# Attention and expert stage: reciprocal denominators as high and low fp32r rows, denominators in units 0 and 1, four key steps in units 35 to 38

### Which function is being tuned?

```python
# attention of the second layer, from qkv and agg (its 5x5 convolution), 2 x 16 heads of 8 channels
q, k = relu(qkv[..., :8]), relu(qkv[..., 8:16])
v1 = concatenate([v, ones])
kv = einsum('bgnd,bgne->bgde', k, v1)
out = einsum('bgnd,bgde->bgne', q, kv)
out = out[..., :8] / (out[..., 8:] + EPS)
out = conv1x1(out, w_proj) * inv + (bn_beta - bn_mean * inv)
x = x + out
# expert network: 8 experts, two chosen per pixel
t = to_tokens(x); n = (t - mean(t)) / sqrt(var(t) + 1e-5)
probs = softmax(n @ router_w); rw = top2(probs) / sum
out = n + sum over e of combine[e] * (gelu(n @ w1[e] + b1[e]) @ w2[e] + b2[e])
x = t + out
```

### What does the change do?

It has three parts. **Spreads:** the reciprocals of each source are no longer held as fp32 but as two fp32r tiles, a rounded high part and the low remainder; `sel` becomes fp32r, and `cast` issues four fp32r matmuls (high for both chunks, low for both chunks, added in the bank) in place of two fp32 ones. The parts of source 0 lie in the norm's `high` and `parts` tiles, the denominators of source 1 in `fix[1]`. VectorE gets a copy and a subtraction for each source. **Denominators:** DEN becomes 0, and the second denominator step comes ahead of the second half reciprocal. For it all relus run in units 54 to 61 and the key matrices in unit 61. **Keys:** steps 0 to 3 move to units 35 to 38, steps 4 to 15 stand in units 47 to 58. The transposed gates and the key matrices swap banks (7 and 3).

```diff
-        heads, head_of, sel = sb("heads", [128, W]), sb("head_of", [128, HEADS]), sb("sel", [128, 2, 128])
+        heads, head_of, sel = sb("heads", [128, W]), sb("head_of", [128, HEADS]), sb("sel", [128, 2, 128], F32R)
...
-        den, rec = sb("den", [128, CH]), two("rec", [128, CH])
-        rows = den
         fix = two("fix", [128, CH])
+        den = [sb("den", [128, CH]), fix[1]]
+        rows = den[0]
+        rech1, recl1 = sb("rech1", [128, CH], F32R), sb("recl1", [128, CH], F32R)
...
+        rech, recl = [norm.high[0], rech1], [norm.parts[0], recl1]
...
-        hid_bank, moe_bank, turned = lambda n: bank(n % 2), lambda m: bank(2 if m % 2 else 4), bank(3)
+        hid_bank, moe_bank, turned = lambda n: bank(n % 2), lambda m: bank(2 if m % 2 else 4), bank(7)
...
-        kv = lambda b, s: bank(4 if early(b) else 7)[:, s * 256:s * 256 + 129]
+        kv = lambda b, s: bank(4 if early(b) else 3)[:, s * 256:s * 256 + 129]
...
-        keys_from = lambda b: (0, 22)[b] if early(b) else KEYS
+        def key_at(b, i):
+
+            if early(b):
+                u = i - (0, 22)[b]
+                return u if 0 <= u < KVS else None
+            return KEY_SLOTS.index(i) if i in KEY_SLOTS else None
+
...
-        DEN, NUM, CAST, PROJECT, MEANS, CENTRE = 2, 4, 6, 9, 25, 28
-        INVERT, SCALE, LOGITS, TURN_LOGITS, EXP, KEYS, RELU = 36, 40, 43, 46, 49, 47, 58
+        DEN, NUM, CAST, PROJECT, MEANS, CENTRE = 0, 4, 6, 9, 25, 28
+        INVERT, SCALE, LOGITS, TURN_LOGITS, EXP, RELU = 36, 40, 43, 46, 49, 54
+        KEY_SLOTS, KEY_MATRICES = (35, 36, 37, 38) + tuple(range(47, 59)), 61
...
                     if p == 0 and s == 0:
                         pe.wait_ge(den_done, b * 2 + 2)
+                        if b:
+                            pe.wait_ge(gates_act, b * 2)
...
                     if p == 0:
-                        pe.wait_ge(rec_done, (b * 2 + s + 1) * 2)
+                        pe.wait_ge(rec_done, (b * 2 + s + 1) * 4)
...
-                    for r in range(2):
-                        c = 2 * p + r
-                        nc.tensor.matmul(bank(6 + r), sel[on(c % 4), c // 4, :], rec[s][on(c % 4), :], start=True, stop=True).then_inc(cast_pe, 1)
+                    for half in range(2):
+                        values = (rech, recl)[half][s]
+                        for r in range(2):
+                            c = 2 * p + r
+                            last = nc.tensor.matmul(bank(6 + r), sel[on(c % 4), c // 4, :], values[on(c % 4), :],
+                                                    start=(half == 0), stop=(half == 1))
+                    last.then_inc(cast_pe, 2)
...
                     if u == 0 and not early(b):
+                        pe.wait_ge(norm.std_act, norm.at[1] + b - 1 + 2)
+                    if KEY_SLOTS[u] == 47 and not early(b):
                         pe.wait_ge(rows_done, b)
...
                     if u == 0 and not early(b):
-                        pe.wait_ge(exp_in, b)
+                        pe.wait_ge(kv_ready, b)
...
-                    if i < 2:
-                        relu(b, 6 + i)
...
+                setup(nc.vector.tensor_copy(wide(sel), sel32))
...
-                    nc.vector.tensor_scalar(den[:, :], bank(5 + s), eps_a[:, :], None, ALU.add).then_inc(den_done, 1)
+                    nc.vector.tensor_scalar(den[s][:, :], bank(5 + s), eps_a[:, :], None, ALU.add).then_inc(den_done, 1)
...
+                def split_reciprocal(b, s):
                     if b:
                         dve.wait_ge(cast_pe, b * 4 * PAIRS)
...
+                    nc.vector.tensor_copy(rech[s][:, :], den[s][:, :]).then_inc(rec_done, 1)
+                    dve.wait_ge(rec_done, (b * 2 + s) * 4 + 3)
+                    nc.vector.tensor_tensor(recl[s][:, :], den[s][:, :], rech[s][:, :].bitcast(F32), ALU.subtract).then_inc(rec_done, 1)
+                    dve.wait_ge(rec_done, (b * 2 + s) * 4 + 4)
...
                     if i == DEN + 2:
+                        denominator(b, 1)
                         reciprocal(b, 0, 1)
-                        denominator(b, 1)
-                    if i == DEN + 3 or i == DEN + 4:
-                        reciprocal(b, 1, i - DEN - 3)
+                    if i == DEN + 3:
+                        split_reciprocal(b, 0)
+                        reciprocal(b, 1, 0)
+                    if i == DEN + 4:
+                        reciprocal(b, 1, 1)
+                        split_reciprocal(b, 1)
...
-                        if b + 2 < B and i == UNITS - 1:
+                        if b + 2 < B and i == KEY_MATRICES:
                             key_matrices(b + 2)
```

More of the change, by code:

```diff
@@ L1997, in keys @@
                 def keys(b, i):
-                    u = i - keys_from(b)
-                    if 0 <= u < KVS:
-                        turn(b, u)
-                    if 0 < u <= KVS:
-                        products(b, u - 1)
+                    if key_at(b, i) is not None:
+                        turn(b, key_at(b, i))
+                    if key_at(b, i - 1) is not None:
+                        products(b, key_at(b, i - 1))
                 for b in range(-2, B):
```

25 lines of the change are left out of this document (13 added, 12 removed).

### What does the profiler show before the change?

One profiled execution on the slowest core, in us unless ns is written; L12 is line 12 of the kernel. 1 busy time (PEld: TensorE's weight loads), 2 busy tenths in 40 slices (PEclk: granted clock), 3 DMA queues, 4 the chain that ended last, 5 costly groups with the idle time before them and its releaser, 6 DMA issues. The chain is left out here.

```text
span 3372.5 us, 65666 instructions
## 1 busy us (share of the span) xinstructions
PE 2998.9 (89%) x26308; PEld 1662.9 (49%) x26308; DVE 1694.6 (50%) x2317; ACT 1509.2 (45%) x2275; POOL 854.8 (25%) x694
## 2 busy tenths in 40 slices
PE   6796837999999867999996869999999999999989
PEld 1293214555555434656654425546464645546455
DVE  6732865777775321111112255655565646556475
ACT  4423614677776531121213434545454545545434
POOL 3603502444444311111110112121312122121222
PEclk7686758999999868999997889999999999999999
DMA  5626742144444227777766444646455564646344
GB/s 194 240 40 218 296 190 89 75 153 156 156 156 158 107 103 185 216 208 216 207 182 237 125 145 153 233 140 225 148 193 192 176 200 159 216 144 223 108 147 159
DMA packets 233869, 579.30 MB, mean 172 GB/s; under 512 B 38444, under 2 KB 105260, under 8 KB 225068
## 3 DMA queue, kind: packets, MB, share of 16 engines
q1 hardware_dynamic: 233684, 576.88, 51.4%
HBM read 383.86 MB, written 192.94 MB: 171 GB/s over the span
## 5 line engine op out<-in xcount | busy, mean ns | idle before, releaser
L2162 DVE TENSOR_TENSOR d_hid_scaled<-d_hid_scaled,d_gate 128x512 f32<-128x512 f32 x512 | 401.9, 797 | 436.1 <-PE d_ps L1860 265.6
L1860 PE MATMUL d_ps<-d_hid_scaled,d_w 128*128 128x512 f32 x1024 | 524.6, 594 | 4.5 <-DVE d_hid_scaled L2162 4.5
L1558 PE MATMUL c_ps<-c_pad,c_weight 32*32 32x512 f32 x13824 | 474.8, 602 | 28.9 <-ACT c_pad L1510 18.2
L2029 ACT ACTIVATE d_hid_scaled<-d_ps,d_b 128x512 f32<-128x512 f32 x512 | 349.3, 687 | 327.2 <-PE d_ps L1848 320.5
L1558 PEld LDWEIGHTS c_ps<-c_pad,c_weight 32*32 32x32 f32 x13824 | 287.1, 103 | 216.7 <-issue 132.0
L1846 PE MATMUL d_ps<-d_tnh,d_w1h 128*128 128x512 f32 x512 | 318.3, 622 | 19.7 <-ACT d_hid_scaled L2029 19.0
L2114 POOL CAST d_tnh<-d_TN 128x512 fp32r<-128x512 f32 x64 | 47.3, 739 | 856.5 <-PE d_ps L1848 819.3
L1189 PE MATMUL b_ps<-b_hid,b_w2s 128*128 128x512 f32 x512 | 260.4, 593 | 0.0
L1619 DVE COPY c_pad<-c_P 128x1024 f32<-128x1024 f32 x48 | 33.4, 696 | 415.7 <-PE c_ps L1558 380.8
L1510 ACT ACTIVATE c_pad<-c_P 128x1024 f32<-128x1024 f32 x48 | 51.8, 1080 | 393.4 <-PE c_ps L1558 373.6
L1860 PEld LDWEIGHTS d_ps<-d_hid_scaled,d_w 128*128 128x128 f32 x1024 | 194.2, 190 | 51.9 <-DVE d_hid_scaled L2162 5.9
(11 more groups left out here) (259 smaller groups left out, 5520.4 us busy)
## 6 DMA issues: line engine op xcount, KB each, us to landing
d_gate<-scratch_gates SPq DMA_DIRECT2D x256, 512.0 KB, 4.6
scratch_qkv<-b_qkv SPq DMA_DIRECT2D x64, 768.0 KB, 3.5
c_P<-scratch_qkv SPq DMA_DIRECT2D x192, 256.0 KB, 4.6
scratch_agg<-c_out SPq DMA_DIRECT2D x192, 256.0 KB, 4.9
d_buf<-scratch_qkv SPq DMA_DIRECT2D x96, 512.0 KB, 4.0
d_buf<-scratch_agg SPq DMA_DIRECT2D x96, 512.0 KB, 4.0
p_X<-in_x SPq DMA_DIRECT2D x8, 2048.0 KB, 7.4
scratch_s<-p_X SPq DMA_DIRECT2D x8, 2048.0 KB, 6.3
```

The costliest lines, as they stand in the source:

```text
L1558: end = nc.tensor.matmul(ps[on(i), k * QUADS + h, :].rearrange("p (b r w) -> p b r w", b=2, w=HB), weight[k][on(q), 2 * r + x, on(h)], pad ...
L1860: nc.tensor.matmul(moe_bank(n // E), w2[:, e, :], scaled[n % 3][:, :], start=False, stop=(e == E - 1)).then_inc(moe_pe, 1)
L2029: nc.scalar.activation(hid[n % 3][:, :], hid_bank(n), ACT.Gelu, bias=b1[:, n % E:n % E + 1]).then_inc(hid_done, 1)
L2162: nc.vector.tensor_tensor(scaled[n % 3][:, :], hid[n % 3][:, :], gate[k][:, n % 2 * CH:(n % 2 + 1) * CH], ALU.mult).then_inc(scaled_done, 1)
```

### How long did it take before?

| what | us |
|---|---|
| median of 3 runs | 3374.39 |
| lowest, highest run | 3373.03, 3383.49 |
| the profiled execution | 3374.29 |
| its span | 3372.5 |
| PE busy in the span | 2998.9 (89%) |
| DVE, ACT, POOL busy | 1694.6, 1509.2, 854.8 |
| L1908 (the cast's matmuls), mean of one instruction | 0.639 |
| L2190 (half a reciprocal), mean | 1.751 |

### Did it help?

Change in run time: -1.2%.

| | before | after |
|---|---|---|
| median (runs) | 3373.71 (4) | 3334.89 (4) |
| lowest, highest | 3371.76, 3383.49 | 3330.49, 3344.06 |
| the profiled execution, its span | 3374.29, 3372.5 | 3344.06, 3342.3 |

The ratio is 0.988, with a 95% interval from 0.985 to 0.991: 38.8 us faster by the medians. The forecast was 50.5 us (3323.8), the range 3306 to 3347.

What follows compares the result with a forecast made beforehand. TensorE was taken to set the pace, with few gaps. Savings of 16.3 (A), 18.6 (B), 3.6 (C), 3 (D) and 9 (E) sum to 50.5 us off 3374.3, giving 3323.8 us, range 3306 to 3347.

Steps and rivals of the forecast that it cites:

- rival 2: VectorE's chain some 3 us longer a phase (splits slowed beside GpSimd, missed waits), B zero: 3342.4 us, chance 0.13.
- B: Start of a phase, unit 59 to the next third numerators: 3.1 us saved in phases 1 to 6, 18.6 in all.
- A: Casts on TensorE: 0.64 us instead of 1.05 for pairs 1 to 3, less 1.3 given back: 16.3 us saved.
- C: Four key steps in units 35 to 38: gain 0.6 us in phases 0 to 5, 3.6 in all.
- D: TensorE at 1.2 GHz after the 2.30 us gap: half clock avoided in two of three places, 3 us saved.
- E: First image: denominators' order, casts and phase 0's start, with two more relus ahead of the square root: 9 us saved.
- Rivals 1 and 4: 1: a cast's four matmuls do not overlap, 3345.6 us, chance 0.10; 4: slower by the gates' round trip, 3385, chance 0.05.

Runs made afterwards that it cites:

- pool_later: The changed kernel with GpSimd's three operations for an image's third tile held until two units later: 3325.03 us.
- den_late: The changed kernel with the denominators' matmuls back in units 2 and 3 (DEN = 2), VectorE's denominator, reciprocal and split steps two units later too: 3368.94 us.
- key_first: The changed kernel with ScalarE's two key copies of unit 37 issued ahead of the norm's split instead of behind it: 3326.75 us.
- fp32_casts: The changed kernel with the fp32 spreads and reciprocals of before, no splits; keys, relus and denominators as changed: 3338.11 us.

### Why was the prediction right, and where it was off?

Which side, and the time within its range, were right: 38.8 us came for 50.5. The range held because it reached up to rival 2, which has no gain in term B; half of B came. By its own steps:

**A, the spreads.** Right in size: 0.66 us a cast for 0.64, a saving of 0.39 for 0.42, 42 casts, 16.4 for 16.3. That the totals agree is in part luck: the saving of a cast is 1.3 us short over 42 casts, and the 1.3 taken off for numerators of pairs 2 and 3 did not come. The second round begins 0.34 us after the first, not 0.22, and the next unit 0.32 after that, not 0.42. The second weight load begins 0.11 us after the first matmul of its own row group, which is then in flight. The Trainium skill, "TensorE: Matmul & The Clock Gate", Part 3, says that a load overlaps matmuls in flight only where the row group differs (its account of the mechanism also has loads into a background weight buffer pulled ahead). Here a load starts beside a matmul in flight in its own row group, so the "only" does not hold, and the measurement decides.

**B, the start of a phase, was the step that failed.** 8.9 us came (6 x (4.27 - 2.34 - 0.44)) for 18.6. It is short by 1.6 us a phase, 1.5 for 3.1. From unit 59's start to the third numerators it is 35.5 us, where the count gave 34.3: 1.2 us. The other 0.4 is the start of the count, since the 44.5 us of the earlier trace rows is not the shortest form before (44.1, 2887.47 to 2931.59). The term counted VectorE's chain link by link, and the reciprocals and weightings were right. The two splits took 1.14 each for 1.4, 0.5 us less. Wrong was the duration of four scales, taken as 0.6 each from a quiet place. They took 1.71 and 2.37 for two, beside GpSimd, 1.5 more than two quiet pairs of 1.29. pool_later gives 1.33 of it back. One of the two pairs stood just as slow in the trace of before, in a row that was not looked at:

```profile
2365.21 2.37 DVE L2162 TENSOR_TENSOR d_hid_scaled<-d_hid_scaled,d_gate 128x512 f32<-128x512 f32 x2
```

That is rival 2 by its mechanism, at half its size. Rival 2 named the splits as what GpSimd might slow; in this kernel they just miss it, in den_late they do not.

The deeper fault is that A and B were booked as separate gains. The kernel with A left out has the same time. Without splits B would have been 3.25 a phase (186.99 - 183.30 - 0.44), what the forecast had with them; the splits took 1.76 back, and that is 3/4 of what six casts saved.

**C, the early keys.** Forecast +6.4 us between the mean's and the inverse's spread, measured +6.7 (33.3 for 26.6); the wait 1.65 for 1.6, in the unit and behind the instruction named. The gain is 0.44 a phase for 0.6, so 2.6 for 3.6. The forecast let the hole stand as a given; key_first shows that an exchange of two instructions closes it.

**D, the clock.** 3.7 for 3. The long gap is gone. Matmuls at 1.2 GHz are left in two of the six phases: for 0.8 us behind phase 0's gaps of 3.01 and 0.82 (granted clock 0.51 from 1993 to 1997 us), and for 0.6 behind the gaps of 0.73 and 1.11 of one start (0.50 from 2359 to 2361.5). Behind the same two gaps of the other starts there are none. A third phase is 0.2 longer at full clock, by a wait of 1.90 for the value copy where the others have 1.65.

**E, the first image.** 5.0 for 9. The relus cost 2.2 at the first denominators (forecast 1.95), and up to the gates' turn the stretch is 3.8 shorter (forecast 4). But phase 0's start gave 1.2 instead of 5. There the gates come late, VectorE's queue is full behind them, and splits and slow scales count whole:

```profile
1972.33 1.29 DVE L2178 TENSOR_TENSOR d_hid_scaled<-d_hid_scaled,d_gate 128x512 f32<-128x512 f32 x2 [8.60 <-DMA d_gate<-scratch_gates]
...
1984.65 0.43 DVE L2210 CAST d_rech<-d_fix 128x512 fp32r<-128x512 f32 x1
1985.11 1.07 DVE L2212 TENSOR_TENSOR d_recl<-d_fix,d_rech 128x512 fp32r<-128x512 f32 x1
1986.21 3.31 DVE L2178 TENSOR_TENSOR d_hid_scaled<-d_hid_scaled,d_gate 128x512 f32<-128x512 f32 x2
```

Two scales took 3.31. Without the splits this start is 5.9 us shorter (27.7 for 33.6 in fp32_casts).

The five terms as measured, 16.4 + 8.9 + 2.6 + 3.7 + 5.0, are 36.6 of the 37.6; the last 1.0 lies behind the last image's third numerators.

Rivals 1 and 4 did not occur: casts overlap, and no scale waits for gates outside phase 0. The criterion set beforehand, a phase less than 4 us shorter means a wrong step, was met on the right side only just (4.27), and a step was wrong all the same.

### What carries over to other kernels?

When work is taken from the busiest engine by giving another engine something to do first, put both on the chain that ends last and count the difference; here three quarters of what 0.39 us off each of six casts saved in a phase was paid back by two splits that stood ahead of the first of them, and all of it with phase 0's start. If the added step is needed only for later uses, let the first use do without it. Take durations from the place where the instruction will stand, with a look at what GpSimd does at that time. When a change also exchanges two steps on another engine, give the exchange a run of its own: here it was worth an estimated 1.8 us a phase, more than the keys that moved with it.
